# Second layer's loop: all four tiles' head sums on VectorE, none on TensorE, and the projection one block later

### Which function is being tuned?

```python
x = x + s * g                                     # end of the first layer
xn = _layernorm(x, axis=-1)
# s: attention among the 16 heads (8 wide) of one token
qkv = jnp.einsum('bnm,fm->bnf', xn, Wqkv).reshape(b, n, 16, -1)
q, k, v = qkv[..., :dh], qkv[..., dh:2 * dh], qkv[..., 2 * dh:]
scores = jnp.einsum('bnhd,bngd->bnhg', q, k) / SCALE
attn = jax.nn.softmax(scores, axis=-1)
out = jnp.einsum('bnhg,bngd->bnhd', attn, v)
s = jnp.einsum('bni,mi->bnm', out.reshape(b, n, -1), Wproj) + bproj
# g: eight experts of three linear layers, weighted by the two best gates
for e in range(E):
    h = jax.nn.relu(xn @ w1[e] + b1[e])
    h = jax.nn.relu(h @ w2[e] + b2[e])
    y = y + cw[..., e:e + 1] * (h @ w3[e] + b3[e])
x = x + s * _silu(y)
```

### Which lines change?

Tile 0 is handled like the other three: GpSimd writes its weighted values in the layout of the others (17 values a head, the weights themselves in the last row, so that the sum gives the denominator too), and VectorE sums them. The 16 matmuls on TensorE and VectorE's three small operations for tile 0 are gone. `red`, `rden` and `heads_out` cover four tiles in place of three. On TensorE `heads_T` moves behind expert 4 and `project` behind expert 6, into bank 0. VectorE's `half_sp` (projection and bias, halved) and GpSimd's final two operations for a block move into the pass two blocks later; `gate_y` (the product with the gate) stays one block later. Two blocks at each end now stand outside the loop, in place of one.

```diff
@@ -24,7 +24,7 @@
 C_BG = C_LB2 + E
 NCOL = C_BG + 1
 HG = HD + 1
-NSUM = TB - 1
+NSUM = TB
 G_, R_, K_, V_ = 0, 1, 2, 3
 RW = P + 1
...
@@ -340,7 +337,7 @@
             return ap.rearrange("p (b t) -> p b t", b=NSEQ)
         def av_of(p, t):
-            return av[(p + t - 1) % 2]
+            return av[t % 2]
         block = ctx.enter_context(nc.Block())
...
@@ -466,17 +469,10 @@
             def weigh_v(i, p, t, first):
                 pool.wait_ge(b_a.sem, b_a.at(i, t + 1))
-                if t == 0:
-                    if not first:
-                        pool.wait_ge(b_avp.sem, b_avp.at(i, 0))
-                    a_b = A0.rearrange("p (h g) -> p g h", h=H).unsqueeze(3).to_broadcast([P, H, H, HD])
-                    v_b = vs1[:, t, :].rearrange("p (g d) -> p g d", g=H).unsqueeze(2).to_broadcast([P, H, H, HD])
-                    nc.gpsimd.tensor_tensor(av0.rearrange("p (g h d) -> p g h d", g=H, h=H), a_b, v_b, ALU.mult).then_inc(b_av.sem, 1)
-                else:
-                    a = av_of(p, t)
-                    a_b = a[:, :, HD, :].unsqueeze(2).to_broadcast([P, H, HD, H])
-                    v_b = vs1[:, t, :].rearrange("p (d g) -> p d g", g=H).unsqueeze(1).to_broadcast([P, H, HD, H])
-                    nc.gpsimd.tensor_tensor(a[:, :, 0:HD, :], a_b, v_b, ALU.mult).then_inc(b_av.sem, 1)
+                a = av_of(p, t)
+                a_b = a[:, :, HD, :].unsqueeze(2).to_broadcast([P, H, HD, H])
+                v_b = vs1[:, t, :].rearrange("p (d g) -> p d g", g=H).unsqueeze(1).to_broadcast([P, H, HD, H])
+                nc.gpsimd.tensor_tensor(a[:, :, 0:HD, :], a_b, v_b, ALU.mult).then_inc(b_av.sem, 1)
             def add_expert(i, p, e):
                 if e == 0:
...
@@ -486,10 +482,14 @@
                 pool.wait_ge(b_ys.sem, b_ys.at(i, e + 1))
                 nc.gpsimd.tensor_tensor(y[p], y[p], ysc[e % 2], ALU.add).then_inc(b_ya.sem, 1)
-            def add_x(i, p):
+            def gate_y(i, p):
                 pool.wait_ge(b_th.sem, b_th.at(i, 1))
+                pool.wait_ge(b_fin.sem, b_fin.at(i, 0))
                 nc.gpsimd.tensor_tensor(gy, th1, y[p], ALU.mult).then_inc(b_gy.sem, 1)
+
+            def add_x(i):
+
                 pool.wait_ge(b_gy.sem, b_gy.at(i, 1))
                 pool.wait_ge(b_sb.sem, b_sb.at(i, 1))
                 nc.gpsimd.tensor_tensor(fin, sp1, gy, ALU.mult).then_inc(b_fin.sem, 1)
...
@@ -497,25 +497,31 @@
                 pool.wait_ge(out_done, i * 16 + 16)
                 nc.gpsimd.tensor_tensor(obuf[:, :, :], byt(fin), x_all[:, tiles(i), :], ALU.add).then_inc(b_out.sem, 1)
-            def layer1(i, p, first=False):
-                if not first:
+            def layer1(i, p, before=2):
+                if before:
                     add_expert(i - 1, 1 - p, 7)
-                weigh_v(i, p, 0, first)
+                weigh_v(i, p, 0, not before)
                 add_expert(i, p, 0)
                 for t in range(1, TB):
                     add_expert(i, p, 2 * t - 1)
-                    weigh_v(i, p, t, first)
+                    weigh_v(i, p, t, not before)
                     add_expert(i, p, 2 * t)
-                if not first:
-                    add_x(i - 1, 1 - p)
-
-            layer1(0, 0, first=True)
-            with pool.Fori(0, (NB - 2) // 2) as r:
+                    if t == 1 and before > 1:
+                        add_x(i - 2)
+                if before:
+                    gate_y(i - 1, 1 - p)
+
+            layer1(0, 0, before=0)
+            layer1(1, 1, before=1)
+            with pool.Fori(1, (NB - 2) // 2) as r:
+                layer1(r * 2, 0)
                 layer1(r * 2 + 1, 1)
-                layer1(r * 2 + 2, 0)
+            layer1(NB - 2, 0)
             layer1(NB - 1, 1)
             add_expert(NB - 1, 1, 7)
-            add_x(NB - 1, 1)
+            add_x(NB - 2)
+            gate_y(NB - 1, 1)
+            add_x(NB - 1)
         @block.scalar
         def _(act):
...
@@ -647,12 +653,9 @@
             def exps(i, p, t, first):
                 act.wait_ge(b_sc.sem, b_sc.at(i, t + 1))
-                if t == 0:
-                    av_(A0, S[t % 2], ACT.Exp, scale=0.125).then_inc(b_a.sem, 1)
-                else:
-                    if t == NSUM or not first:
-                        act.wait_ge(b_avr.sem, b_avr.at(i, t - 2))
-                    av_(av_of(p, t)[:, :, HD, :], S[t % 2].rearrange("p (h g) -> p h g", h=H), ACT.Exp, scale=0.125).then_inc(b_a.sem, 1)
+                if t >= 2 or not first:
+                    act.wait_ge(b_avr.sem, b_avr.at(i, t - 1))
+                av_(av_of(p, t)[:, :, HD, :], S[t % 2].rearrange("p (h g) -> p h g", h=H), ACT.Exp, scale=0.125).then_inc(b_a.sem, 1)
             def copy_kv(i, t, first):
                 act.wait_ge(b_qkvp.sem, b_qkvp.at(i, t + 1))
...
@@ -660,10 +663,7 @@
                     act.wait_ge(b_av.sem, b_av.at(i, t + 1 - TB))
                 qkv = banks[1 + t % 2][:, 0:3 * P].rearrange("p (h c) -> p h c", h=H)
                 v_h = qkv[:, :, 2 * HD:3 * HD]
-                if t == 0:
-                    av_(vs1[:, t, :].rearrange("p (h d) -> p h d", h=H), v_h, ACT.Copy)
-                else:
-                    av_(vs1[:, t, :].rearrange("p (d h) -> p d h", h=H), v_h.rearrange("p h d -> p d h"), ACT.Copy)
+                av_(vs1[:, t, :].rearrange("p (d h) -> p d h", h=H), v_h.rearrange("p h d -> p d h"), ACT.Copy)
                 av_(ks[:, t, :].rearrange("p (h d) -> p h d", h=H), qkv[:, :, HD:2 * HD], ACT.Copy).then_inc(b_kv.sem, 1)
             def copy_xT(i):
...
@@ -708,13 +708,14 @@
                 expert_step(i, p, 2)
                 if not first:
                     tanh1(i - 1, 1 - p)
-                    copy_oT(i - 1)
                 exps(i, p, 1, first)
                 expert_step(i, p, 3)
                 copy_kv(i, 3, first)
                 expert_step(i, p, 4)
                 exps(i, p, 2, first)
                 expert_step(i, p, 5)
+                if not first:
+                    copy_oT(i - 1)
                 if not last:
                     copy_kv(i + 1, 0, False)
                 expert_step(i, p, 6)
...
@@ -1010,27 +1011,12 @@
                 s3 = S[t % 2].rearrange("p (h g) -> p h g", h=H)
                 v.tensor_tensor(s3, s3, mx[t % 2].unsqueeze(2).to_broadcast([P, H, H]), ALU.subtract).then_inc(b_sc.sem, 1)
-            def denominators0(i):
-                dve.wait_ge(b_a.sem, b_a.at(i, 1))
-                own_at["den"] = own.add(v.tensor_reduce(den0, A0.rearrange("p (h g) -> p h g", h=H), X, ALU.add))
-
-            def inverses0(i):
-                dve.wait_ge(dve_own, own_at["den"])
-                own_at["rden0"] = own.add(v.reciprocal(rden0, den0))
-
-            def heads_out0(i):
-
-                dve.wait_ge(b_avp.sem, b_avp.at(i, 1))
-                dve.wait_ge(dve_own, own_at["rden0"])
-                v.tensor_tensor(o1[:, 0:P].rearrange("p (h d) -> p h d", d=HD), banks[0][:, 0:P].rearrange("p (h d) -> p h d", d=HD),
-                                rden0.unsqueeze(2).to_broadcast([P, H, HD]), ALU.mult).then_inc(b_of.sem, 1)
-
             def sum_av(i, p, t, first=False):
                 dve.wait_ge(b_av.sem, b_av.at(i, t + 1))
-                if t == 1 and not first:
+                if t == 0 and not first:
                     dve.wait_ge(b_of.sem, b_of.at(i, 0))
-                v.tensor_reduce(red[:, t - 1], av_of(p, t), X, ALU.add).then_inc(b_avr.sem, 1)
+                v.tensor_reduce(red[:, t], av_of(p, t), X, ALU.add).then_inc(b_avr.sem, 1)
             def inverses(i):
                 dve.wait_ge(b_avr.sem, b_avr.at(i, NSUM))
...
@@ -1039,14 +1025,14 @@
             def heads_out(i):
                 dve.wait_ge(dve_own, own_at["rden"])
-                v.tensor_tensor(o1[:, P:TB * P].rearrange("p (j h d) -> p j h d", h=H, d=HD), red[:, :, :, 0:HD],
+                v.tensor_tensor(o1[:, 0:NSUM * P].rearrange("p (j h d) -> p j h d", h=H, d=HD), red[:, :, :, 0:HD],
                                 rden.unsqueeze(3).to_broadcast([P, NSUM, H, HD]), ALU.mult).then_inc(b_of.sem, 1)
             def half_sp(i):
                 dve.wait_ge(b_s.sem, b_s.at(i, 1))
                 dve.wait_ge(b_fin.sem, b_fin.at(i, 0))
-                v.scalar_tensor_tensor(byt(sp1), byt(banks[3][:, :]), 0.5, hbp.unsqueeze(1).to_broadcast([P, TB, P]),
+                v.scalar_tensor_tensor(byt(sp1), byt(banks[0][:, :]), 0.5, hbp.unsqueeze(1).to_broadcast([P, TB, P]),
                                        ALU.mult, ALU.add).then_inc(b_sb.sem, 1)
             def route():
...
@@ -1082,52 +1068,54 @@
                 v.tensor_tensor(cw, first_, second, ALU.add).then_inc(b_cw, 1)
                 dve.wait_ge(b_cw, 1)
-            def layer1(i, p, first=False):
-
-                if not first:
+            def layer1(i, p, before=2):
+
+                if before:
                     sum_av(i - 1, 1 - p, 2)
                 product(i, 0)
+                if before > 1:
```

(88 more changed lines are left out.)

### What does the profiler show before the change?

One profiled execution on the slowest core, in us unless ns is written; L12 is line 12 of the kernel. 1 busy time (PEld: TensorE's weight loads), 2 busy tenths in 40 slices (PEclk: granted clock), 3 DMA queues, 4 the chain that ended last, 5 costly groups with the idle time before them and its releaser, 6 DMA issues.

```text
span 1129.6 us, 20668 instructions
## 1 busy us (share of the span) xinstructions
PE 978.5 (87%) x5772; PEld 747.7 (66%) x5773; DVE 857.9 (76%) x1403; ACT 648.7 (57%) x1709; POOL 655.6 (58%) x399
## 2 busy tenths in 40 slices
PE   0769999799999999927898999999899989989992
PEld 0345555599999999927766656666566666656661
DVE  6847777566666666658399898888998888988882
ACT  1336666443443443426667787667777766877672
POOL 0165554122222222210068989889988989998896
PEclk9979999899999999965689999999999999999996
DMA  9950000011111111160000000000000000000000
GB/s 256 228 161 28 28 28 19 15 33 38 35 37 33 33 33 33 31 160 10 1 12 1 20 20 0 19 19 19 19 19 0 19 19 19 19 19 0 19 10 19
DMA packets 61247, 43.24 MB, mean 38 GB/s; under 512 B 7177, under 2 KB 54675, under 8 KB 61217
## 3 DMA queue, kind: packets, MB, share of 16 engines
q1 hardware_dynamic: 56864, 34.45, 12.3%
q0 software_dynamic: 4352, 8.43, 2.3%
HBM read 21.03 MB, written 17.90 MB: 34 GB/s over the span
## 4 chain that ended last, share of the span: by engine, by line
PE 49%; DVE 20%; issue 13%; POOL 11%; DMA 2%; ACT 2%; SPq 1%; POOLq 0%; DVEq 0%; ACTq 0%
PE bank L1214 12%; PE bank L1225 11%; POOL work L479 6%; DVE work L998 5%; PE bank L1148 5%; PE bank L1254 5%; PE bank L1168 4%; PE bank L1169 4%; PE bank L1301 4%; DVE work L1033 3%; POOL work L487 3%; DVE work L1002 3%; PE bank L1143 3%; DVE st_all L757 1%; PE bank L1285 1%
## 5 line engine op out<-in xcount | busy, mean ns | idle before, releaser
L1254 PE MATMUL bank<-work,l_sb 128*128 128x512 f32 x512 | 253.7, 619 | 0.0
L479 POOL TENSOR_TENSOR work<-work 128x2048 f32<-128x2048 f32 x48 | 217.1, 4522 | 0.7 <-ACT work L655 0.7
L487 POOL TENSOR_TENSOR work<-work 128x512 f32<-128x512 f32 x128 | 163.4, 1277 | 41.8 <-ACT work L631 39.2
L463 POOL DMA_INDIRECT gs<-work x72 | 70.4, 978 | 200.7 <-DVE work L923 182.4
L631 ACT ACTIVATE work<-bank,work 128x128 f32<-128x128 f32 x512 | 146.4, 369 | 45.6 <-PE bank L1148 30.8
L1148 PEld LDWEIGHTS bank<-l_sb,wts 128*128 128x128 f32 x1024 | 133.8, 193 | 56.6 <-issue 49.1
L1033 DVE TENSOR_REDUCE work<-work 128x144 f32<-128x2304 f32 x48 | 122.4, 2550 | 56.1 <-POOL work L479 55.9
L1254 PEld LDWEIGHTS bank<-work,l_sb 128*128 128x128 f32 x512 | 95.1, 202 | 77.9 <-issue 66.8
L1002 DVE TENSOR_REDUCE work<-work 128x256 f32<-128x2048 f32 x64 | 145.3, 2270 | 1.1
L998 DVE TENSOR_TENSOR work<-bank,work 128x2048 f32<-128x2048 f32 x64 | 146.0, 2282 | 0.0
L1214 PE MATMUL bank<-work 128*128 128x128 f32 x1152 | 141.6, 277 | 0.0
(11 more groups left out here) (169 smaller groups left out, 1553.8 us busy)
## 6 DMA issues: line engine op xcount, KB each, us to landing
xs<-work SPq DMA_DIRECT2D x8, 580.5 KB, 13.1
work<-xs SPq DMA_DIRECT2D x72, 64.5 KB, 1.8
x_all<-in_x SPq DMA_DIRECT2D x8, 512.0 KB, 7.2
wts<-gs SPq DMA_DIRECT2D x8, 512.0 KB, 7.0
work<-s_all SPq DMA_DIRECT2D x16, 256.0 KB, 2.4
out<-wts SPq DMA_DIRECT2D x16, 256.0 KB, 2.3
wts<-in_w1b SPq DMA_DIRECT2D x1, 2322.0 KB, 17.8
l_sb<-in_l SPq DMA_DIRECT2D x3, 512.0 KB
```

The costliest lines, as they stand in the source:

```text
L479: nc.gpsimd.tensor_tensor(a[:, :, 0:HD, :], a_b, v_b, ALU.mult).then_inc(b_av.sem, 1)
L487: nc.gpsimd.tensor_tensor(y[p], y[p], ysc[e % 2], ALU.add).then_inc(b_ya.sem, 1)
L1254: mm(banks[4 + k % 2][:, :], l_sb[n - 1][:, e, :], xT[p] if n == 1 else h1s[e % 2], start=True, stop=True).then_inc(b_h.sem, 1)
```

### How long did it take before?

| what | value |
|---|---|
| median of 3 runs | 1135.7 us (1134.51 to 1139.19) |
| the profiled execution | 1131.41 us, span 1129.6 us |
| busy, share of the span | PE 87%, DVE 76%, POOL 58%, ACT 57% |
| mean granted TensorE clock | 0.930 |
| chain that ended last, by engine | PE 49%, DVE 20%, issue 13%, POOL 11% |

### What was expected?

The prediction took the changed loop to be bound by VectorE and GpSimd at 32.7 us a block; 10 us over 15 blocks plus 2 us at the end, about 12 us off 1135.7, gave 1124 us, range 1110 to 1143.

### Did it help?

The edit saved 2.4% of the run time.

The changed kernel takes 1109.7 us (median of 4 runs, 1108.1 to 1110.78). The kernel before has 1137.45 us over 4 runs. The ratio is 0.9756, with a 95% interval of 0.9725 to 0.9786: faster by about 2.4%, or 28 us.

The account below looks back on a forecast made before the run.

Parts of the forecast that it names:

- block of some 33.4: Loop before the change: two blocks were taken as about 67.5 us, one as some 33.4 us.
- 0.7 less than now: Loop after the change: a block estimated at 32.7 us, 0.7 less, giving 10 us over 15 blocks.
- about 1.9 more: 32.2: VectorE's work a block: gains a 2.55 us sum, loses small operations of about 0.7 us net, reaching 32.2 us.
- some wait stays: Loop after: VectorE and GpSimd hand work to each other through two buffers, so some wait remains, 32.7 us a block.
- TensorE then needs under 28 us a block and stops being a bound: TensorE in the loop: loses tile 0's sum, 3.57 us a block, and most of the 2.85 us wait.
- 2.85 us wait for the heads: TensorE before its transpose: waits 2.85 us a block for finished heads; moving the transpose should take most of it.
- I count 2 us: End of the kernel: 3.57 us of matmuls leave the chain; 2 us counted, since unrolled code may bring more pauses.
- The rival: Loop: VectorE still waits over 2.5 us for GpSimd, a block takes 34.7 us, run about 1150; slower given 0.18.

Follow-up runs that it names:

- the control: The changed kernel, all four tiles summed on VectorE, with only VectorE's maxima and inverses moved from the bank to SBUF: 1131.24 us, ratio to before 0.9966.

### Why the direction was right and the size wrong

The forecast was 1124 us in a range of 1110 to 1143; the kernel took 1109.7 us. The direction was right; the gain was more than twice the 12 us that the forecast's sum gave.

**The main cause.** Before the change a chain over four engines set the loop's pace: VectorE's finished heads, TensorE's transpose, expert 3, 16 matmuls with the identity (3.57 us) and expert 4, ScalarE's weighting, GpSimd's addition and weighted values, VectorE's sums, and the heads again. A lap of it took 68.1 us for two blocks, 34.06 us each, while the fullest engine, TensorE, was busy for 31.2 us a block. The change cut it twice: it took the identity matmuls out, and it moved the transpose behind expert 4. A block fell to 32.86 us, in which VectorE is busy for 32.5 us. Undoing one half of the cut costs little; only both undone bring the chain back (VectorE sums all four tiles in each of these runs, and the matmuls put back work on constant data):

| | transpose late | transpose early |
|---|---|---|
| no identity matmuls | 1109.7 us (the change) | 1115.8 us |
| 16 identity matmuls a block | 1110.6 us | 1156.6 us |

If the two effects simply added, both undone would be near 1116.7 us. The 40 us between come only when the chain is whole. With the transpose put back early alone TensorE waited 4.3 us a block for the heads, and the block grew by only 0.3 us: off the longest lap, the wait cost almost nothing.

**A "block of some 33.4" before, and 32.7 after, "0.7 less than now": this step failed, by the length of the block before.** From the first product of block 1 to that of block 15 the kernel before took 477.1 us, 34.07 us a block. The forecast read a stretch of 67.5 us as two blocks; two blocks take 68.1 us, and half of 67.5 would be 33.75. Single blocks took 33.0 to 34.6 us, so that 33.4 is the length of a short one. The error of 0.67 us over 14 blocks is 9.4 us, more than half of the loop's gain of 17.0 us. With 34.07 in its place the forecast's own sum gives 34.07 - 32.7 = 1.37 us a block, 20.6 us over its 15 blocks, and with its 2 us at the end 22.6 us, close to the 21.5 us between the two traces.

**VectorE "about 1.9 more: 32.2", and since "some wait stays", 32.7 in all: the sum was near, the reason for the wait was not.** The block is 32.86 us. VectorE is busy for 32.5 us of it, 2.1 us more than before where 1.9 were counted. The 0.5 us that were added stood for waits between VectorE and GpSimd, and these didn't stay: once nobody lies behind on the chain, GpSimd's values are ready ahead of time, and VectorE's sums waited 0.5 us in eleven blocks, against 38.7 us in some eleven before. The 0.36 us a block in which VectorE is not busy are nearly all short pauses for which the profile names no other engine. That the total came so near is in part luck. That VectorE binds was shown by leaving out 12 of the 16 values of tile 0's sum: 1.8 us less work took 0.93 us off a block, down to where GpSimd was full.

**"TensorE then needs under 28 us a block and stops being a bound": right in its consequence, a little low in its number.** Over the fourteen blocks TensorE was busy for 28.6 us each, 2.6 us less than before and not 3.57: its other matmuls ran slower (the large ones of the experts 638 ns in place of 622, at a mean granted clock of 0.95 against 0.97). That its 2.85 us wait for the heads would mostly go was right too: 0.0 us. But the forecast booked both as relief of one engine, and what the matmuls cost hangs on the lap and not on TensorE's load: with 16 of them a block put back on constant data the time was 1110.6 us while the transpose stood late, but 1156.6 in place of 1115.8 us with the transpose early.

**At the end "I count 2 us": too small.** From the first product of the last block to the end the kernel went from 57.8 to 54.0 us, 3.8 us; the pauses that more unrolled code was to bring did not make it longer, and the longest "issue" piece on the chain there is now 2.0 us, where it was 4.14.

**The rival, "VectorE still waits over 2.5 us a block for GpSimd, with 1.9 us more to do", about 1150 us, had its mechanism right and its condition wrong.** It comes about when the chain stays whole: with the transpose early again and 16 identity matmuls back, VectorE waited 29.3 us in eleven blocks, and the kernel took 1156.6 us. VectorE's added sum is a cost all the same, as the shortened sum shows; here the gain from the cut chain is larger.

**What stays open.** The medians are 28 us apart, the two traces 21.5 us; where the other executions of the kernel before lose the rest was not seen. Among those recorded beside the experiments the time goes with the mean granted clock of TensorE, from 1127.8 us at 0.931 to 1139.7 us at 0.923; which of the two makes the other isn't shown. No run undid the rest of the change (`half_sp` and the final product a block later, the loop's new ends). With both cuts undone all of that was in place and the kernel took 1156.6 us, so by itself it does not bring the gain; whether the gain needs it is open. And the later place with tile 0 still on TensorE took 1118.9 us, 33.25 us a block with no wait of VectorE for GpSimd. Its block is shorter than the old lap of 34.06 us, so the chain is cut there without moving the sum. But the run carries 2.95 us a block of its own side cost, so that its price as such is open.

### What carries over to other kernels?

When no engine of a loop is full, the period is a lap of waits across engines: take it from an instruction to its own next occurrence over many blocks, never from a stretch of convenient length, and follow the chain once round before pricing parts. What lies on the lap counts whole, whatever its engine's load, and once another bound is reached a second cut of the same lap brings little more (here 6 us or 1 us). Then ask which engine is full after the cut: here VectorE, and work moved onto it in the same change was part of the new bound.

### What did the runs show of the hardware?

A VectorE subtraction of 128x256 took 0.42 us with its second input in a PSUM bank, in every one of its 64 instructions in the changed kernel, where GpSimd is busy 95% of the loop. With both inputs in SBUF it took 1.05 us on average in the run with the late transpose and tile 0 on TensorE. That run's trace shows what it waits for (VectorE's timeline, then GpSimd's):

```profile
890.34 1.13 DVE L1028 TENSOR_TENSOR work<-work,wts 128x256 f32<-128x256 f32 x1
...
908.38 1.05 DVE L1028 TENSOR_TENSOR work<-work,wts 128x256 f32<-128x256 f32 x1
```

```profile
886.67 4.52 POOL L485 TENSOR_TENSOR work<-work 128x2048 f32<-128x2048 f32 x1
...
906.34 2.80 POOL L493 TENSOR_TENSOR work<-work 128x512 f32<-128x512 f32 x2
```

GpSimd's instructions end at 891.19 and 909.14, and VectorE's 0.28 and 0.29 us later. All 43 of these subtractions between 700 and 1060 us ended 0.27 to 0.29 us after a GpSimd instruction that was running when they began, so VectorE stood until GpSimd's instruction was through. The Trainium skill, "SBUF — State Buffer", section "Who interferes with whom", says that a VectorE instruction with two SBUF inputs contends with a GpSimd instruction that reads SBUF, that the port pair they share is locked exclusively, and that the order of issue decides who blocks; this trace agrees, with the 43 ends. How much it costs hangs on where the two meet: the same instruction took 0.54 us on average in the control, 0.42 to 0.93 us between 700 and 1060 us.

TensorE's clock after a wait also lay on the lap. The transpose after a wait of 3.32 us for the heads, at 1016 us of the kernel before, and the one after a wait of 2.68 us; then the stretch from 1016 us (busy times, granted clock in the third column from the end):

```profile
1016.13 1.12 PE L1143 MATMUL bank<-ident,work 128*128 128x128 f32 x4 [3.32 <-DVE work L1042]
...
880.16 0.66 PE L1143 MATMUL bank<-ident,work 128*128 128x128 f32 x4 [2.68 <-DVE work L1042]
...
1016.00:1020.00 4.00, 3.87 (x10) 2.23 (x11) 3.97 (x6) 1.66 (x4) 3.92 (x3) 0.59 0.00 0
```

The clock granted there was 0.59, most of it at the lower level of 1.2 GHz; the transposes took 1.12 us in place of 0.66 and the next four records of an expert 3.00 in place of 1.88, about 1.6 us on the lap beside the wait itself. The wait of 2.68 us at 877.5 us was followed by a clock of 1.00, and one of 2.66 us at 945.5 us by 0.63, so the same place cost this in some blocks and not in others, with waits of nearly the same length.
